# Quantised cross attention: rounding on POOL, and the turned probabilities split over two PSUM banks and over ACT and DVE

### What does this kernel compute?

```python
# D = 256, 16 heads of 16 channels; all 8 x 128 tokens attend to all 1024 context tokens
def _fq_unsigned(x, axis):
    s = jnp.max(x, axis=axis, keepdims=True) / 255.0
    s = jnp.maximum(s, 1e-08)
    q = jnp.clip(jnp.round(x / s), 0.0, 255.0) * s
    return x + jax.lax.stop_gradient(q - x)
...
q = _fq_sym(q, axis=-1)
k = _fq_sym(k, axis=-1)
v = _fq_sym(v, axis=2)
attn = jnp.einsum('bhqd,bhkd->bhqk', q, k)
attn = jax.nn.softmax(attn.astype(jnp.float32), axis=-1)
attn = _fq_unsigned(attn, axis=-1)
out = jnp.einsum('bhqk,bhkd->bhqd', attn, v)
out = jnp.transpose(out, (0, 2, 1, 3)).reshape(B, N, C)
return out @ Wp + bp
```

### What was edited?

POOL rounds each step's 128x1024 exponentials in one operation, which DVE did before. TensorE writes the first three transposed blocks to one PSUM bank and the other five to another, once each, with no second buffer; ACT copies the three to SBUF and DVE the five. A third buffer for exponentials is laid in XT_flat. All 128 steps are written out without a loop, so that the scores read the queries where they lie and DVE's query copies are gone; the output of a tile is made in one piece. Steps are ordered by new semaphores, one for each kind of event. The removed lines of the stage stand in the listing above, and "..." marks where they stood.

```diff
@@ -287,17 +287,17 @@
         inv = sb("inv", [P, QB * HX])
         sq_all = sb("sq_all", [P, NB, HX])
         nsq_all = sb("nsq_all", [P, NB, HX])
-        mx_t = sb("mx_t", [P, 2])
-        nb_t = sb("nb_t", [P, 2])
-        sums_t = sb("sums_t", [P, HX])
+        SBUFS = 2
+        mx_t = sb("mx_t", [P, SBUFS])
+        nb_t = sb("nb_t", [P, SBUFS])
+        sums_t = sb("sums_t", [P, 2, HX])
         rs_t = sb("rs_t", [P, HX])
         sv = sb("sv", [P, KD])
         rv = sb("rv", [P, KD])
-        e_t = probs_zone[:].rearrange("p (r n) -> p r n", r=2)
-        r_t = as_bf16(ctxT[:].rearrange("p k n -> p (k n)")).rearrange("p (r n) -> p r n", r=4)
-
-        rT_t = as_bf16(early[:, o:o + N]).rearrange("p (r n) -> p r n", r=2)
-        qT_t = as_bf16(early[:, o + N + 2 * D:o + 2 * N]).rearrange("p (j t) -> p j t", j=PAIRS)
+        e_t = [probs_zone[:, 0:N], probs_zone[:, N:2 * N], XT_flat[:, 0:N]]
+        EB, RB, TB = 3, 4, 2
+        r_t = as_bf16(ctxT[:].rearrange("p k n -> p (k n)")).rearrange("p (r n) -> p r n", r=RB)
+        rT_t = as_bf16(early[:, o:o + TB * N // 2]).rearrange("p (r n) -> p r n", r=TB)
 
 
 
@@ -762,82 +762,74 @@
                 act.activation(qspT[:, :, b * P:b * P + P], at(("qspT", b)).bitcast(BF16).rearrange("p (j t) -> p j t", j=PAIRS),
                                ACT.Copy).then_inc(free_of(("qspT", b)), 1)
 
...
+        STEPS = NB * HX
+        LT, LAG = 3, 4
+        TURN_A, TURN_V, XO = 4, 5, 6
+        ACT_SHARE = 3 * P
+        scores_ready, maxed, bias_ready = sem("scores_ready"), sem("maxed"), sem("bias_ready")
+        exp_done, rounded, weighted, tile_out = sem("exp_done"), sem("rounded"), sem("weighted"), sem("tile_out")
+        turned_in_psum, copied_a, copied_v = sem("turned_in_psum"), sem("copied_a"), sem("copied_v")
+
+        def scores_at(s):
+            k = 2 * (s % SBUFS)
+            return psum[:, k:k + 2, :].rearrange("p k n -> p (k n)")
+
+        def out_at(b):
+            return psum[:, XO + b % 2, 0:D]
+
+        turn_a = psum[:, TURN_A, :].bitcast(BF16)[:, 0:ACT_SHARE]
+        turn_v = psum[:, TURN_V, :].bitcast(BF16)[:, 0:N - ACT_SHARE]
 
         def cross_pe(pe):
+            pe.wait_ge(wp_ready, KD)
+
+            def scores(s):
+                b, h = s // HX, s % HX
+                if h == 0:
+                    pe.wait_ge(*read(("qspT", b)))
+                if s >= SBUFS:
+                    pe.wait_ge(exp_done, s - SBUFS + 1)
+                r = slice(h % 2 * SPL, h % 2 * SPL + SPL)
+                for n in range(G):
+                    ins = pe.matmul(scores_at(s)[:, n * 512:n * 512 + 512], qspT[r, h // 2, b * P:b * P + P],
+                                    kspT_j[r, h // 2, 4 * n:4 * n + 4, :], start=True, stop=True)
+                ins.then_inc(scores_ready, 1)
+
+            def turn(s):
+                pe.wait_ge(rounded, s + 1)
+                pe.wait_ge(copied_a, s)
+                pe.wait_ge(copied_v, s)
+                for c in range(NB):
+                    to = turn_a[:, c * P:c * P + P] if c * P < ACT_SHARE else turn_v[:, c * P - ACT_SHARE:(c + 1) * P - ACT_SHARE]
+                    ins = pe.transpose(to, r_t[:, s % RB, c * P:c * P + P], ident_b[:])
+                ins.then_inc(turned_in_psum, 1)
+
+            def weighted_values(s):
+                b, h = s // HX, s % HX
+                pe.wait_ge(copied_a, s + 1)
+                pe.wait_ge(copied_v, s + 1)
+                if h == 0 and b >= 2:
+                    pe.wait_ge(tile_out, b - 1)
+                for c in range(NB):
+                    ins = pe.matmul(out_at(b)[:, h * DX:h * DX + DX], rT_t[:, s % TB, c * P:c * P + P],
+                                    v_int[:, c, h * DX:h * DX + DX], start=(c == 0), stop=(c == NB - 1))
+                ins.then_inc(weighted, 1)
+
             for k in range(8):
...
+                pe.wait_ge(banks.free[k], banks.n[k])
+            for s in range(STEPS + LAG):
+                if s < STEPS:
+                    scores(s)
+                if LT <= s < STEPS + LT:
+                    turn(s - LT)
+                if s >= LAG:
+                    weighted_values(s - LAG)
             banks.next = 0
 
             for c in range(NCH + 1):
                 if c < NCH:
                     claim_(pe, ("a2T", c))
...
+                    pe.wait_ge(tile_out, 2 * c + 2)
                     for k in range(KD):
                         for i in range(2):
                             ins = pe.transpose(at(("a2T", c))[:, (2 * k + i) * P:(2 * k + i + 1) * P],
@@ -848,95 +840,71 @@
                     rows_of(pe, ("y", 4, c - 1), XT, Wp2)
 
         def cross_act(act):
...
+            def copy(s):
+                act.wait_ge(turned_in_psum, s + 1)
+                if s >= TB:
+                    act.wait_ge(weighted, s - TB + 1)
+                act.activation(rT_t[:, s % TB, 0:ACT_SHARE], turn_a, ACT.Copy)\
+                   .then_inc(copied_a, 1)
+
+            for s in range(STEPS + LT):
+                if s >= LT:
+                    copy(s - LT)
+                if s >= STEPS:
+                    continue
+                b, h = s // HX, s % HX
+                act.wait_ge(bias_ready, s + 1)
+                if s >= EB:
+                    act.wait_ge(rounded, s - EB + 1)
+                if h == 0 and b >= 2:
+                    act.wait_ge(tile_out, b - 1)
+                act.activation(e_t[s % EB], scores_at(s), ACT.Exp, bias=nb_t[:, s % SBUFS:s % SBUFS + 1],
+                               scale=sq_all[:, b, h:h + 1], accum_out=sums_t[:, b % 2, h:h + 1]).then_inc(exp_done, 1)
             for c in range(NCH):
                 act.wait_ge(*filled(("a2T", c)))
                 act.activation(XT[:, :, 2 * c * P:2 * c * P + 2 * P], at(("a2T", c)).rearrange("p (k n) -> p k n", k=KD),
                                ACT.Copy).then_inc(free_of(("a2T", c)), 1)
 
...
         def cross_dve(dve):
...
+            def output(b):
+                dve.wait_ge(weighted, HX * (b + 1))
+                dve.reciprocal(rs_t[:], sums_t[:, b % 2, :]).then_inc(qs_ready, 1)
+                dve.wait_ge(qs_ready, b + 1)
+                dve.tensor_tensor(H[:, b, :].rearrange("p (h c) -> p h c", c=DX),
+                                  out_at(b).rearrange("p (h c) -> p h c", c=DX),
+                                  rs_t[:].unsqueeze(2).to_broadcast([P, HX, DX]), ALU.mult).then_inc(tile_out, 1)
+                dve.wait_ge(tile_out, b + 1)
+
+            def copy(s):
+                dve.wait_ge(turned_in_psum, s + 1)
+                if s >= TB:
+                    dve.wait_ge(weighted, s - TB + 1)
+                dve.tensor_copy(rT_t[:, s % TB, ACT_SHARE:], turn_v)\
+                   .then_inc(copied_v, 1)
+
+            for s in range(STEPS + LT):
+                if s >= STEPS:
+                    copy(s - LT)
+                    continue
+                b, h = s // HX, s % HX
+                k = s % SBUFS
+                dve.wait_ge(scores_ready, s + 1)
+                dve.tensor_reduce(mx_t[:, k:k + 1], scores_at(s), AX, ALU.max).then_inc(maxed, 1)
+                dve.wait_ge(maxed, s + 1)
+                dve.tensor_scalar(nb_t[:, k:k + 1], mx_t[:, k:k + 1], nsq_all[:, b, h:h + 1], LN255, ALU.mult, ALU.add)\
+                   .then_inc(bias_ready, 1)
+                if s >= LT:
+                    copy(s - LT)
+                if b and h == LAG + 2:
+                    output(b - 1)
+            output(NB - 1)
+
+        def cross_pool(pool):
+            for s in range(STEPS):
+                pool.wait_ge(exp_done, s + 1)
+                if s >= RB:
+                    pool.wait_ge(turned_in_psum, s - RB + 1)
+                pool.tensor_scalar(r_t[:, s % RB, :], e_t[s % EB], MAGIC, MAGIC, ALU.add, ALU.subtract).then_inc(rounded, 1)
 
 
         Z_X, Z_G, Z_U, Z_H, Z_Y = range(5)
@@ -1769,6 +1737,7 @@
             norm_layer(2, 2)
             grouped_attention_pool(pool)
             norm_layer(3, 3)
+            cross_pool(pool)
             norm_layer(4)
             experts_pool(pool)
             norm_layer(5)
@@ -1808,7 +1777,7 @@
             sp.dma_start(W_gu, W["w_gu"]).then_inc(s_w["w_gu"], 16)
             sp.dma_start(W_dn, W["w_dn"]).then_inc(s_w["w_dn"], 16)
 
-            sp.wait_ge(banks.full[XS + 2], base2[XS + 2] + NB * HX // 2)
+            sp.wait_ge(scores_ready, STEPS)
             sp.dma_start(W_sh, W["w_sh"]).then_inc(s_w["w_sh"], 16)
             sp.dma_start(W_sd, W["w_sd"]).then_inc(s_w["w_sh"], 16)
             experts_sp(sp)
```

More of the change, by code:

```diff
@@ L763, in queries_act @@
                                ACT.Copy).then_inc(free_of(("qspT", b)), 1)
[L765 to L790, removed]
@@ L792, in cross_pe @@
-        def cross_pe(pe):
-            for k in range(8):
[L794 to L834, removed]
@@ L839, in cross_pe @@
                     claim_(pe, ("a2T", c))
-                    pe.wait_ge(a_ready, 2 * (2 * c + 2))
+                    pe.wait_ge(tile_out, 2 * c + 2)
```

(31 more changed lines are left out.)

### What does the profiler show before the change?

How to read it: one execution, slowest core, us unless ns; L and a number is a source line. 1 busy time by engine, 2 the same in 40 slices (tenths; PEclk the granted TensorE clock), 3 DMA queues, 4 the chain that set the end, 5 groups by cost and what they waited for, 6 DMA issues and landing times.

```text
span 1099.7 us, 19208 instructions
## 1 busy us (share of the span) xinstructions
PE 1024.9 (93%) x5878; PEld 664.3 (60%) x5879; DVE 718.7 (65%) x2279; ACT 579.5 (53%) x1273; POOL 152.5 (14%) x215
## 2 busy tenths in 40 slices
PE   5999989999969999999999769999999998899996
PEld 2677975666646666666666535555555556645665
DVE  0433346644467777777777889999999996542225
ACT  1211112222246666666666569999999998222220
POOL 4102010000442222222222200000000000120003
PEclk9955668999989999999999955555555555799999
DMA  9000000111500000000000550000000001011112
GB/s 356 26 1 1 1 1 1 38 38 54 245 0 2 1 0 0 0 0 0 0 0 0 230 230 1 2 0 0 0 0 0 0 0 58 1 48 43 39 47 87
DMA packets 14802, 42.58 MB, mean 39 GB/s; under 512 B 2608, under 2 KB 9776, under 8 KB 13616
## 3 DMA queue, kind: packets, MB, share of 16 engines
q1 hardware_dynamic: 13296, 37.89, 9.0%
q0 software_dynamic: 768, 2.10, 0.6%
q10 hardware_dynamic: 704, 2.16, 0.6%
HBM read 36.11 MB, written 6.03 MB: 38 GB/s over the span
## 4 chain that ended last, share of the span: by engine, by line
PE 76%; DVE 12%; issue 6%; ACT 2%; POOL 2%; DMA 2%; DVEq 0%; SPq 0%; ACTq 0%; POOLq 0%
PE psum L1196 20%; PE psum L806 9%; PE psum L411 7%; PE psum L815 7%; PE psum L1018 5%; PE psum L431 5%; PE psum L441 4%; PE psum L423 4%; PE psum L973 3%; PE psum L448 3%; DVE mx_t L913 3%; PE psum L1028 2%; PE psum L417 2%; DMA X<-in_x 1%; PE psum L825 1%
## 5 line engine op out<-in xcount | busy, mean ns | idle before, releaser
L913 DVE TENSOR_REDUCE mx_t<-psum 128x1 f32<-128x1024 f32 x128 | 156.6, 1223 | 14.4 <-DVE H L893 3.4
L815 PEld LDWEIGHTS psum<-ident_b,ctxT 128*128 128x128 bf16 x1024 | 98.4, 141 | 104.4 <-DVE ctxT L930 78.5
L861 ACT ACTIVATE probs_zone<-psum,nb_t,sq_all 128x1024 f32<-128x1024 f32 x128 | 153.6, 1200 | 12.0 <-DVE nb_t L927 12.0
L806 PE MATMUL psum<-kspT,early 64*128 64x512 bf16 x256 | 130.9, 617 | 12.8 <-ACT probs_zone L861 11.4
L815 PE MATMUL psum<-ident_b,ctxT 128*128 128x128 bf16 x1024 | 131.9, 310 | 0.0
L875 ACT ACTIVATE early<-psum 128x1024 bf16<-128x1024 bf16 x128 | 130.7, 1022 | 0.3 <-PE psum L815 0.2
L474 ACT ACTIVATE probs_zone<-probs_zone,region 128x128 f32<-128x128 f32 x256 | 99.6, 390 | 28.5 <-DVE region L530 28.5
L411 PE MATMUL psum<-region 128*128 128x384 f32 x256 | 101.1, 519 | 0.8 <-DVE region L498 0.8
L525 DVE CUSTOM_DVE_ANT_0 probs_zone<-psum,late 128x128 f32<-128x128 f32 x256 | 59.1, 287 | 58.8 <-issue 39.3
L1196 PE MATMUL psum<-early,region 128*128 128x256 f32 (+4 forms) x368 | 86.5, 393 | 1.7 <-ACT region L1501 0.9
L562 POOL TENSOR_TENSOR region<-region 128x320 f32<-128x320 f32 x64 | 55.1, 861 | 220.3 <-DVE region L507 220.3
(11 more groups left out here) (246 smaller groups left out, 1676.2 us busy)
## 6 DMA issues: line engine op xcount, KB each, us to landing
early<-in_fc SPq DMA_DIRECT2D x16, 256.0 KB, 2.8
region<-in_w_dn SPq DMA_DIRECT2D x1, 4096.0 KB, 32.4
region<-in_w_qkv SPq DMA_DIRECT2D x1, 3072.0 KB, 12.8
region<-in_WoT SPq DMA_DIRECT2D x1, 2048.0 KB, 20.4
early<-x_slots SPq DMA_DIRECT2D x16, 128.0 KB, 2.1
x_slots<-H SPq DMA_DIRECT2D x1, 1920.0 KB, 21.0
y_slots<-early SPq DMA_DIRECT2D x15, 128.0 KB, 1.7
region<-in_b_qkv SPq DMA_DIRECT2D x1, 1536.0 KB, 16.0
```

The lines of the kernel that those rows point to most:

```text
L806: ins = pe.matmul(psum[:, k + n, :], qT_t[r, h // 2, :], kspT_j[r, h // 2, 4 * n:4 * n + 4, :], start=True, stop=True)
L815: ins = pe.transpose(psum[:, k, :].bitcast(BF16)[:, c * P:c * P + P], r_t[:, hh % 4, c * P:c * P + P], ident_b[:])
L861: act.activation(e_t[:, h % 2, :], psum[:, k:k + 2, :].rearrange("p k n -> p (k n)"), ACT.Exp, bias=nb_t[:, h % 2:h % 2 + 1], scale=scale_ ...
L913: dve.tensor_reduce(mx_t[:, h % 2:h % 2 + 1], psum[:, k:k + 2, :].rearrange("p k n -> p (k n)"), AX, ALU.max)\
```

### How long did it take before?

| | before |
|---|---|
| time, median of 3 (lowest to highest) | 1103.12 us (1102.5 to 1104.5) |
| the profiled execution's span | 1099.7 us |
| busy over the whole span: PE, DVE, ACT, POOL | 1024.9, 718.7, 579.5, 152.5 us |
| stretch 640 to 927 us (287 us), busy: PE, DVE, ACT, POOL | 272.79, 267.66, 275.21, 0.00 us |
| granted TensorE clock in that stretch | 0.51 |

### What happened to the run time?

Change in run time: +16.0%.

| | before | after |
|---|---|---|
| time, median | 1103.54 us | 1278.82 us (1276.1 to 1281.47) |
| ratio to before, 95% interval | | 1.1601 [1.1572, 1.1631] |
| the profiled execution's span | 1099.7 us | 1279.7 us |
| exponentials, first to last start | 643.4 to 924.7 us | 645.7 to 1098.2 us |
| period of a step, from those starts | 2.215 us | 3.563 us |

What follows compares the result with a forecast made beforehand. TensorE was taken to bound at 2.14 us a step, same low clock: 1103 - 10 (time above its period) + 4 (outputs), less a few us for earlier rounding, gave 1094 us; 1070 to 1117 us, 8 times in 10.

Steps and rivals of the forecast that it cites:

- the size of POOL's rounding: POOL's rounding of 1024 columns each step: estimated at 1.2 to 1.9 us, half to four fifths of the two-input slope.
- The worst case of the prediction: POOL's rounding goes at the two-input slope: 2.34 us a step, POOL bounds, 1119 us; slower had 0.24.
- TensorE's own period: Scores and transposes inside a tile: 2.14 us a step without idle time, left as it is by the change.
- the low clock: TensorE keeps its low granted clock all stage; at full clock DVE's 1.95 us would bound, near 1070 us.
- the five blocks on DVE: DVE's part of the copy taken over from ACT: 0.5 us, from 691 ns for a whole copy on DVE.
- one output per tile: DVE's output made once a tile: some 0.5 us beyond the slack each time, 4 us in all.
- the long steps of the kernel before: Steps where a tile changes: 2.75 us, 0.56 us of them waiting for ACT behind DVE's output and query copies.

### Why was the prediction wrong?

**Main cause.** One POOL operation, which adds and subtracts the large number on 128x1024 f32 values, takes 3.66 us. It must run once in each of the 128 steps, and without it the rest of the stage needs 2.15 us a step on average. POOL then works without a break, the transposes wait for it in all 128 steps (1.40 us of TensorE idle in each), and the mean distance of two exponentials goes from 2.215 to 3.563 us: 127 x 1.348 = 171 of the 180 us between the spans of the two profiled executions. The median time grew by 175 us. With POOL rounding only half of the columns (1.92 us) the kernel took 1095.0 us, and with its operation made a plain copy of all columns (1.04 us) 1094.5 us.

**The failed step.** The step that failed is the size of POOL's rounding. The prediction took POOL's two-input operations (861 ns at 320 columns and 324 ns at 64, so 2.10 ns a column) and estimated that one input would need half to four fifths of that, 1.2 to 1.9 us for 1024 columns. It measured 3.34 ns a column and 0.21 us fixed. What it went by was the number of inputs, and what the operation costs goes by its arithmetic: beside an idle DVE, 1024 columns took 1.04 us as a copy, 2.77 us with one constant added, and 3.64 us with one added and one subtracted. Two inputs and one addition took 1.89 us. The worst case of the prediction, 2.34 us and 1119 us in all, was drawn from the same slope and lay just outside its own range of 1070 to 1117 us, so the range could not hold the time either. That POOL would bound if its operation took longer than a step was said; the size was the error. The trace of the kernel before has no POOL operation with constants of more than 32 columns, so the term that decided the outcome rested on an analogy. The Trainium skill, page "GPSIMD Engine Reference", section 4.1 "Engine selection", has one-input operations on this engine at roughly line rate. For the copy the runs agree (1036 ns for 1024 columns, about 1 ns a column); for a tensor_scalar they do not, with one arithmetic step (2773 ns) or two (3637 ns), and the measurement decides.

**What held.** The prediction had TensorE's own period at 2.14 us at the low clock and the five blocks on DVE at 0.5 us. With POOL rounding only half of the columns, TensorE's transposes came 2.13 to 2.14 us apart, the granted clock stayed at 0.50, and DVE's copy of 640 columns took 0.48 us. It had one output per tile add some 0.5 us; a step with an output took 2.51 us in place of 2.13, which is 0.38 us. That all but the rounding would bring the kernel to 1094 us is what the two kernels with a short POOL operation measured: 1095.0 us with half of the rounding and 1094.5 us with a plain copy. They leave half of the rounding or all of it out, so that is no time of a complete kernel, but it shows that the unbuffered pair of turned banks and the code without a loop, taken together with the rest, cost nothing here; no run separates them.

**A reading that was off.** The prediction put the long steps of the kernel before (2.75 us in place of 2.14) where a tile changes, behind DVE's output and its query copies. TensorE's scores are far apart 14 times between 660 and 926 us (2.47 us once, then 2.73 to 2.76 us), each time eight steps after the last and each time behind the output of a half tile. The query copies lie between, and no step there is longer. From the kernel before, 724 to 728 us and 655 to 915 us:

```profile
724.77 0.29 DVE L893 TENSOR_TENSOR H<-psum,rs_t 128x128 f32 x1 [0.17 <-DVE rs_t L890]
...
728.45 1.03 PE L806 MATMUL psum<-kspT,early 64*128 64x512 bf16 x2 [0.56 <-ACT probs_zone L861]
```

```profile
L883 DVE TENSOR_SCALAR early<-early 128x512 bf16 (+1 forms) x15 | 4.3, 285 | 0.0
```

With half of the columns rounded on POOL and the output in one piece, TensorE has nine long steps between 655 and 918 us, of 2.44 to 2.52 us. Over TensorE's usual step the long ones then add up to some 3 us in place of some 8, which is most of the 7 us by which that kernel is faster than the one before. That leaving out the query copies saves any of it is not shown.

**Rivals that fell.** That DVE's use of SBUF stretches POOL's operation: it takes 3.66 us beside a busy DVE and 3.64 us beside an idle one. That another part of the change carries the loss: with the rounding alone put back on DVE the kernel took 1127.7 us, 151 us less, and there DVE, busy for 247.9 of 250 us, bounds with 2.4 us a step. That passing every column through POOL costs by itself: as a plain copy of all columns it left the kernel at 1094.5 us.

### What carries over to other kernels?

An idle engine is only a place for work if the very operation, with its arithmetic steps and its columns, is known to fit the period there; here POOL had 2.14 us and needed 3.66. Three buffers of exponentials and four of rounded probabilities let the work before POOL run ahead by a few steps and did not change the 3.6 us between POOL's operations. Before work is moved to POOL, time that one operation at two sizes, and look whether fewer columns or fewer arithmetic steps bring it under the period: here half of the columns did (1.92 us). The other half then needs a place too, and no kernel here has one. By my estimate DVE has too little room for it: it was busy for 216 of 250 us in the kernel with half of the columns rounded, which leaves some 0.3 us a step, and its roundings of 320 columns in 0.32 us and of 704 in 0.52 us make some 0.42 us for 512 columns.

### What did the runs show of the hardware that I had not expected?

- On POOL a constant costs more than a second tensor: 1024 f32 columns with one constant added took 2773 ns, with a second tensor added 1891 ns. The second arithmetic step adds 3637 - 2773 = 864 ns, 0.84 ns a column.
- DVE's roundings, which read f32 from SBUF, and POOL's operations disturb each other. In the kernel with POOL's extra operations in the stage, the view of DVE's line L931 has these durations, where the same operation of the kernel before went no higher than 522 ns:

```profile
L931 DVE TENSOR_SCALAR ctxT<-probs_zone x128: 509/517/1282, 641.2 to 935.4; 128x704 bf16<-128x704 f32 x128
```

  The median is that of the steps in which POOL is idle. From 683 to 740 us, where POOL works, this rounding took 885 ns on average and the one of 320 columns 575 ns, against 517 and 322 ns in the kernel before:

```profile
L931 DVE TENSOR_SCALAR ctxT<-probs_zone 128x704 bf16<-128x704 f32 x21 | 18.6, 885 | 0.0
L925 DVE TENSOR_SCALAR ctxT<-probs_zone 128x320 bf16<-128x320 f32 x21 | 12.1, 575 | 0.4
```

  The stage suffers from it: its exponentials go from 639.5 to 933.8 us, 13 us longer than before, with 24 POOL operations that nothing in the stage needs. POOL's operations grow too, the short ones on average from 1069 to 1238 ns at 256 columns, and one addition on 1024 columns once from 2.77 to 3.27 us. The Trainium skill, page "SBUF — State Buffer", section "Who interferes with whom", describes a port pair that DVE, in some of its modes, and GpSimd (POOL) share as an exclusive lock, held for a whole instruction. That the two disturb each other agrees with it; a wait for the whole instruction does not show. A rounding of DVE ran at its usual length inside a POOL operation, and the longest one, 1.28 us, grew by 0.77 us only, so the measurement decides:

```profile
682.91 3.64 POOL L955 TENSOR_SCALAR XT<-XT 128x1024 bf16<-128x1024 f32 x1 [63.46 <-DVE ctxT L931]
...
684.46 0.52 DVE L931 TENSOR_SCALAR ctxT<-probs_zone 128x704 bf16<-128x704 f32 x1
```

  In the changed kernel DVE reads its five blocks from PSUM, and they took 0.49 us beside POOL as well as with POOL idle.
- TensorE stayed at a granted clock of 0.50, its 1.2 GHz, in every kernel of this study from 650 to 900 us, with 1.40 us of idle time a step in the kernel after and with next to none (99 of 100 us busy from 700 to 800 us) where POOL rounded half of the columns.
